# Weight rounding moved to GpSimd, half of y made within the slots, and another order after them

## The edit

On POOL a weight piece is scaled and given the rounding constant, and for all of w2 and the DVE half of w1 a second pass takes the constant away; DVE then clips in one pass where it had two. The transposes, divisions and the making of y for groups 0 and 1 go into slots 12, 18 and 19, its square and its largest value to slot 20. In the late rounds and behind them the orders change on PE, DVE, ACT and POOL: `turn_sums` of group 3 goes ahead of the last part of the first product, its evacuation and that of the second y go from ACT to DVE, `mean_h(0)` goes ahead of the last clips of w2, and on ACT `deviations(1, ...)` goes ahead of `squares(0, ...)`. At the start the mask row is spread by a matmul over 128 rows, and the idle matmuls are 8 and 2 where they were 5 and 5. Cut to its core:

```diff
-MEAN_SLOT = {2: 0, 17: 1}
-W1_DVE_SLOT = {16: 1, 18: 3, 20: 5, 21: 7}
-W1_ACT_SLOT = {15: 0, 17: 2, 19: 4, 21: 6}
-W2_ACT_SLOT = {1: 0, 3: 1, 5: 2, 9: 3, 11: 4, 13: 5}
-W2_DVE_SLOT = {8: 6, 12: 7}
+MEAN_SLOT = {0: 0, 15: 1}
+TURN_SLOT = {12: 0, 18: 1}
+Y_SLOT = {19: 0}
+Y_MAX_SLOT = 20
+W1_ACT_SLOT = {12: 0, 14: 2, 18: 4, 20: 6}
+W1_DVE_SLOT = {13: 1, 16: 3, 17: 5, 21: 7}
+W2_ACT_SLOT = {1: 0, 3: 1, 5: 2, 7: 3, 8: 4, 11: 5}
+W2_DVE_SLOT = {8: 6, 10: 7}
...
-WARM = 5
+WARM = (8, 2)
...
-        inv_turn = [bank[0:NPROD, 0:P // 2].bitcast(BF16) for bank in (ks[:, 1], mx[:, first_free + 1])]
+        inv_turn = [bank[0:NPROD, 0:P // 2].bitcast(BF16) for bank in (single, pv)]
...
                 def turn_sums(g):
                     pe.wait_ge(o_evac, g + 1)
+                    if g < 2:
+                        n, bank = max_use("turn", g)
+                        pe.wait_ge(mx_read, n - 1)
+                        turned = mx[:, bank]
+                    else:
+                        pe.wait_ge(*((inv_back, 1), (o_divided, 1))[g - 2])
+                        turned = single
...
                 def first_product(t, c):
                     pe.wait_ge(y_back, t + 1)
-                    pe.wait_ge(inv_back, t + 1)
...
                     for q in range(TT):
                         pe.matmul(f1_bank[t][c], y_t[:, t, q], w1q[q][:, 512 * c:512 * (c + 1)], start=(q == 0), stop=False)
+                    if c == 0:
+                        pe.wait_ge(inv_back, t + 1)
+                        pe.wait_ge(b1_spread, 16 * NPROD)
...
+                    if b in TURN_SLOT:
+                        turn_sums(TURN_SLOT[b])
+                    if b in Y_SLOT:
+                        make_y(Y_SLOT[b])
                 for r in LATE:
                     key_round(r)
                     if r == GROUPS * TT - TT - 1:
                         last_row_out()
-                    if r == GROUPS * TT - TT:
-                        turn_sums(0)
-                    if r == GROUPS * TT - TT + 1:
-                        make_y(0)
-                    if r == GROUPS * TT - 1:
+                    if r == GROUPS * TT - 3:
+                        turn_y(0)
+                    if r == GROUPS * TT - 2:
                         turn_inv(0)
                     values(r - 1, 0)
                     values(r - 1, 1)
-                    if r == GROUPS * TT - TT:
-                        turn_sums(1)
-                    if r == GROUPS * TT - TT + 2:
-                        turn_y(0)
-                turn_sums(2)
+                    if r == GROUPS * TT - 2:
+                        turn_sums(2)
...
                 first_product(0, 2)
+                turn_sums(GROUPS - 1)
                 first_product(0, 3)
-                turn_sums(GROUPS - 1)
                 make_y(1)
...
# DVE
                 def clip_weight(i, n):
-                    dve.tensor_scalar(part, raw[:, i, c, cols], -ROUND, 1.0, ALU.add, ALU.min).then_inc(w_cut[i], 1)
-                    dve.wait_ge(w_cut[i], n + 1 if i else c + 1)
-                    dve.tensor_scalar(part, part, -1.0, None, ALU.max).then_inc((w1_ready_dve, w2_ready)[i], 1)
+                    dve.tensor_scalar(w_quant[i][c][:, cols], raw[:, i, c, cols], 1.0, -1.0, ALU.min, ALU.max
+                                      ).then_inc((w1_ready_dve, w2_ready)[i], 1)
...
+                    if b in TURN_SLOT:
+                        divide(TURN_SLOT[b])
+                    if b in Y_SLOT:
+                        y_copy(0)
+                    if b == Y_MAX_SLOT:
+                        largest(0)
+                y_variance(0)
                 add_last_row()
-                clip_weight(1, 0)
-                divide(0)
-                divide(1)
-                clip_weight(1, 1)
-                clip_weight(1, 2)
-                largest(0)
                 quantise_y(0)
                 y_turn_evac(0)
                 inv_evac(0)
+                clip_weight(1, 0)
+                clip_weight(1, 1)
+                clip_weight(1, 2)
                 divide(2)
                 clip_weight(1, 3)
                 clip_weight(1, 4)
+                sums_evac(GROUPS - 1)
...
                 divide(GROUPS - 1)
+                clip_weight(1, 5)
+                y_copy(1)
                 largest(1)
+                y_variance(1)
                 quantise_y(1)
                 y_turn_evac(1)
                 inv_evac(1)
-                clip_weight(1, 5)
-                clip_weight(1, 6)
                 mean_h(0)
                 centre(0, 0)
                 centre(0, 1)
                 shift(0)
                 largest_h(0)
+                clip_weight(1, 6)
                 clip_weight(1, 7)
                 mean_h(1)
...
# ACT
+                    if b == Y_MAX_SLOT:
+                        y_squares(0)
...
-                silu(0, 0)
-                sums_evac(GROUPS - 1)
-                silu(0, 1)
-                silu(0, 2)
-                silu(0, 3)
-                y_evac(1)
+                silu(0, 0, 1)
+                silu(0, 2, 3)
                 y_squares(1)
...
                 gelu(1, 0)
                 gelu(1, 1)
+                deviations(1, 0)
+                deviations(1, 1)
                 squares(0, 0)
                 squares(0, 1)
-                deviations(1, 0)
-                deviations(1, 1)
                 h_turn_evac(0, 0)
                 h_turn_evac(0, 1)
...
# POOL
                 def scale_weight(i, n):
-                    pool.wait_ge(wscale_ready[i], 1)
                     for p in range(PIECES):
-                        pool.tensor_scalar(piece(i, n, p), piece(i, n, p), wstat[:, i, 2:3], ROUND, ALU.mult, ALU.add
-                                           ).then_inc(w_scaled[i], 1)
+                        scaled = pool.tensor_scalar(piece(i, n, p), piece(i, n, p), wstat[:, i, 2:3], ROUND, ALU.mult, ALU.add)
+                        scaled.then_inc(w1_scaled if i == n % 2 == 0 else w_step, 1)
+
+                def shift_weight(i, n):
+                    for p in range(PIECES):
+                        shifted[0] += 1
+                        pool.wait_ge(w_step, shifted[0])
+                        pool.tensor_scalar(piece(i, n, p), piece(i, n, p), 1.0, -ROUND, ALU.mult, ALU.add
+                                           ).then_inc(w_shifted[i], 1)
...
+                pool.wait_ge(wscale_ready[0], 1)
                 for n in range(2 * WCH):
                     scale_weight(0, n)
+                    if n % 2:
+                        shift_weight(0, n)
+                pool.wait_ge(wscale_ready[1], 1)
+                for n in range(2 * WCH):
+                    scale_weight(1, n)
+                    shift_weight(1, n)
+                    if n == 3:
+                        y_root(0)
+                y_root(1)
                 pool.wait_ge(b2_loaded, 16)
...
                 for k in range(CT):
                     add = pool.tensor_tensor(xs[:, k], xs[:, k], b2_all[:], ALU.add)
                 add.then_inc(x_added, 1)
-
-                for n in range(2 * WCH):
-                    scale_weight(1, n)
```

More of the change, by code:

```diff
@@ L77, in max_uses @@
         uses.append(("max", b + LEAD))
-        for slots, name in ((K_SLOT, "k"), (ROW_SLOT, "row"), (MEAN_SLOT, "mean")):
+        for slots, name in ((K_SLOT, "k"), (ROW_SLOT, "row"), (MEAN_SLOT, "mean"), (TURN_SLOT, "turn"), (Y_SLOT, "y")):
             if b in slots:
@@ L111, in build @@
         xs = sb("xs", [P, CT, T])
-        mask_row, row_mask = sb("mask_row", [1, T]), sb("row_mask", [P, T])
+        mask_rows, row_mask = sb("mask_rows", [P, T]), sb("row_mask", [P, T])
         wqk_in = sb("wqk_in", [P, GROUPS, 2, CT, P])
@@ L152, in build @@
         y_quant = raw[:, 0, 3, 0:T]
-        y_junk = raw[:, 0, 3, T:2 * T]
         w2q = [chunk.rearrange("p (k t) -> p k t", t=T) for chunk in w_quant[1]]
@@ L173, in build @@
         single = ks[:, 2]
-        o_turn = single.rearrange("p (k i d e) -> p k i d e", k=TT, i=GH, d=DH)
         y_rows = y_quant_turn = single
-        inv_turn = [bank[0:NPROD, 0:P // 2].bitcast(BF16) for bank in (ks[:, 1], mx[:, first_free + 1])]
+        inv_turn = [bank[0:NPROD, 0:P // 2].bitcast(BF16) for bank in (single, pv)]
         prod = [pv[:], single]
@@ L191, in build @@
         abs_summed, mean_step, wscale_ready = ([sem(f"{n}{i}") for i in range(2)] for n in ("abs_summed", "mean_step", "wscale_ready"))
-        w_scaled, w_cut = ([sem(f"{n}{i}") for i in range(2)] for n in ("w_scaled", "w_cut"))
+        w1_scaled, w_shifted, w_step = sem("w1_scaled"), [sem(f"w{i + 1}_shifted") for i in range(2)], sem("w_step")
         w1_ready_act, w1_ready_dve, w2_ready = sem("w1_ready_act"), sem("w1_ready_dve"), sem("w2_ready")
+        mask_cleared = sem("mask_cleared")
         abs_summed_dve = sem("abs_summed_dve")
@@ L406, in turn_sums @@
                     pe.wait_ge(o_evac, g + 1)
[L407 to L410, removed]
-                    else:
```

(117 more changed lines are left out.)

## What the kernel has to compute

```python
# attention: per batch element x is (256, 512); 16 heads of 16
att = einsum('bhqd,bhkd->bhqk', Q, K) / sqrt(16) + b[0]
att = softmax(att * m + (1 - m) * -1e30)
y = einsum('bhqk,bhkd->bhqd', att, V)            # back to (b, 256, 512)

def act_quant(x):                                # per row
    scale = 127 / clip(max(abs(x)), 1e-5)
    return clip(round(x * scale), -128, 127) / scale
def weight_quant(w):                             # one mean for the whole weight
    scale = 1 / clip(mean(abs(w)), 1e-5)
    return clip(round(w * scale), -1, 1) / scale
def bitlinear(x, w, b):
    return act_quant(rms_norm(x)) @ weight_quant(w).T + b

h = silu(bitlinear(y, w1, b1))                   # (256, 2048)
h = layer_norm(gelu(h), ln_g, ln_b)
out = x + bitlinear(h, w2, b2)                   # (256, 512)
```

## Where the time went without the edit

| | before |
|---|---|
| time, median of 3 runs | 146.4 us (145.93 to 146.53) |
| the profiled execution: its own time, its span | 146.9 us, 144.8 us |
| spans of the eight cores | 143.4 to 144.8 us |
| PE busy | 123.7 us (85%) |
| DVE busy | 95.4 us (66%) |
| ACT busy | 88.8 us (61%) |
| POOL busy | 41.1 us (28%) |
| granted PE clock, mean per core | 0.960 to 0.975 |

### Its profile

One profiled execution on the slowest core, in us unless ns is written; L12 is line 12 of the kernel. 1 busy time (PEld: TensorE's weight loads), 2 busy tenths in 40 slices (PEclk: granted clock), 3 DMA queues, 4 the chain that ended last, 5 costly groups with the idle time before them and its releaser, 6 DMA issues.

```text
span 144.8 us, 2069 instructions; the slowest of 8 cores (143.4 to 144.8 us)
## 1 busy us (share of the span) xinstructions
PE 123.7 (85%) x761; PEld 49.0 (34%) x761; DVE 95.4 (66%) x149; ACT 88.8 (61%) x146; POOL 41.1 (28%) x63
## 2 busy tenths in 40 slices
PE   6999999999999999999899899599729806688891
PEld 2243443434323332333332353233413202144450
DVE  4112669767658766399979968754169799559912
ACT  0031479618748549486879867676492999838130
POOL 8000000000699300150089970100010500698000
PEclk9999999999999999999999999999999965899999
DMA  5699999999786000000000000000000000000011
GB/s 134 166 323 313 304 329 325 326 275 288 174 302 226 5 0 0 0 0 7 0 0 0 5 6 1 0 5 0 0 0 0 0 2 0 2 0 0 5 72 72
DMA packets 4796, 13.28 MB, mean 92 GB/s; under 512 B 673, under 2 KB 689, under 8 KB 4018
## 3 DMA queue, kind: packets, MB, share of 16 engines
q1 hardware_dynamic: 4640, 13.14, 28.9%
q10 hardware_dynamic: 146, 0.00, 0.1%
HBM read 12.59 MB, written 0.52 MB: 91 GB/s over the span
## 4 chain that ended last, share of the span: by engine, by line
PE 58%; DVE 22%; ACT 9%; issue 6%; POOL 3%; DVEq 0%; ACTq 0%; POOLq 0%
PE mx L323 15%; DVE max_cols L627 8%; PE mx L297 6%; PE pv L399 6%; PE ks L285 5%; PE ks L487 3%; PE ks L335 3%; PE mx L456 3%; PE ks L480 2%; DVE k_rows L802 2%; PE ks L456 2%; PE ks L309 2%; PE ks L414 2%; DVE raw L670 2%; DVE hstat L808 2%
## 5 line engine op out<-in xcount | busy, mean ns | idle before, releaser
L627 DVE TENSOR_REDUCE max_cols<-mx 128x2 f32<-128x1024 f32 x32 | 38.5, 1221 | 12.4 <-PE mx L323 12.2
L1054 POOL TENSOR_SCALAR raw<-raw,wstat 128x512 f32<-128x512 f32 x32 | 23.9, 767 | 43.2 <-DVE wstat L658 43.2
L323 PE MATMUL mx<-k_rows,q_rows 32*128 32x512 f32 x128 | 32.7, 637 | 1.5 <-DVE max_cols L627 1.3
L905 ACT ACTIVATE probs<-ks 128x512 f32<-128x512 f32 x44 | 23.9, 597 | 11.2 <-PE ks L335 11.2
L335 PE MATMUL ks<-q_rows,k_rows 32*128 32x512 f32 x88 | 28.3, 638 | 0.0
L399 PE MATMUL pv<-probs,vone 128*32 128x256 f32 x256 | 19.2, 389 | 0.2 <-ACT o_sums L919 0.2
L487 PE MATMUL ks<-zeros 128*128 128x512 bf16 x31 | 11.6, 522 | 6.8 <-ACT k_rows L981 5.6
L885 ACT ACTIVATE spare<-raw 128x1024 bf16<-128x1024 f32 x14 | 14.6, 1049 | 0.0
L323 PEld LDWEIGHTS mx<-k_rows,q_rows 32*128 32x128 f32 x128 | 9.3, 183 | 14.4 <-issue 8.0
L399 PEld LDWEIGHTS pv<-probs,vone 128*32 128x32 f32 x256 | 5.7, 108 | 18.0 <-issue 10.6
L867 ACT ACTIVATE q_rows<-ks,row_consts 128x512 f32<-128x512 f32 x4 | 2.8, 688 | 13.1 <-PE ks L285 13.1
(11 more groups left out here) (155 smaller groups left out, 186.5 us busy)
## 6 DMA issues: line engine op xcount, KB each, us to landing
raw<-w SPq DMA_DIRECT2D x8, 1024.0 KB, 18.1
wqk_in<-wqk SPq DMA_DIRECT2D x4, 256.0 KB, 9.8
g_all<-ln_g SPq DMA_DIRECT2D x1, 1024.0 KB, 18.0
b_all<-ln_b SPq DMA_DIRECT2D x1, 1024.0 KB, 19.8
xs<-x SPq DMA_DIRECT2D x2, 256.0 KB, 5.4
out<-raw SPq DMA_DIRECT2D x2, 256.0 KB, 2.0
wv_in<-wv SPq DMA_DIRECT2D x1, 256.0 KB, 7.0
b_all<-b SPq DMA_DIRECT2D x1, 256.0 KB, 15.1
```

The source lines that it names most:

```text
L323: mm = pe.matmul(mx[:, bank + b], q_rows[lane(j), g, P * i:P * (i + 1)], k_rows[lane(j), g], start=True, stop=True)
L627: dve.tensor_reduce(cols, mx[:, bank:bank + 2], AX, ALU.max, negate=True).then_inc(mx_read, 1)
L905: act.activation(probs[:, r % ROUNDS, j], ks[:, bank], ACT.Exp).then_inc(ks_read, 1)
L1054: pool.tensor_scalar(piece(i, n, p), piece(i, n, p), wstat[:, i, 2:3], ROUND, ALU.mult, ALU.add).then_inc(w_scaled[i], 1)
```

## Timing with the edit

New time over old: 1.0102, so slower.

| | before | after |
|---|---|---|
| time, median of 4 runs | 146.47 us (145.93 to 146.84) | 148.12 us (146.79 to 148.95) |
| the profiled execution: time, span | 146.9, 144.8 us | 148.24, 146.4 us |
| spans of the eight cores | 143.4 to 144.8 us | 143.9 to 146.4 us |
| PE, DVE, ACT, POOL busy | 123.7, 95.4, 88.8, 41.1 us | 125.7, 94.9, 86.9, 54.1 us |
| granted PE clock, mean per core | 0.960 to 0.975 | 0.941 to 0.953 |

The ratio is 1.0102, 95% interval 1.0059 to 1.0145: slower by 1.0%, where 144.3 us was forecast.

The account below looks back on a forecast made before the run. PE bounds the slots, then waits for DVE; ACT, DVE and POOL chains bound the end. 3.0 us won ahead, gelu about 5 us earlier, 3 us given back: 146.4 - 2.1 gives 144.3 us, range 142.6 to 146.3.

Parts of the forecast that it names:

- The slots grow by 2.0 us of TensorE: Slots: three moved transpose sets add 2.0 us of PE; a dropped 0.80 us clip pass and fewer waits leave 0.5 us.
- The late rounds gain 2.8 us: Late rounds: 2.0 us of transposes and most of PE's 1.73 us wait go, less 0.9 us of exp waits; 2.3 net.
- The second y comes 0.7 us sooner: Behind the first product: last sums turned one part earlier, divide hidden under PE's work; total gain reaches 3.0 us.
- The mean that stood behind two clips goes ahead: ACT's deviations waited 2.91 us for this mean; moved ahead, it lets the second tile's gelu end about 5 us earlier.
- The deviations ahead of the squares, and two clips, give back 3 us: Last chains: 2 x 1.13 us of deviations first, POOL's queue before the second norm, and 0.5 us of DVE clips.
- The new start is worth 0.3 us at most: Program start: the new start was claimed to gain no more than 0.3 us.
- its way to slower, 147.5 us: Slots stretch by 2 us plus bank waits, deviations cost 2.3 us with DVE slowed by POOL; slower had chance 0.10.

## Afterwards

### Why the kernel became slower, and where the prediction went wrong

The forecast was 144.3 us, 2.1 us faster; measured were 148.12 us against 146.47 us.

**The main cause of the slower time is the order on ScalarE**: the second tile's deviations ahead of the first tile's squares. With the squares put back ahead of them and nothing else changed, the new kernel took 145.02 us, 3.1 us less, of which 2.0 us lie in the stages that the order can reach. With that order alone put into the old kernel it took 149.71 us, 3.1 us more than 146.57, and 2.8 us of that lie in those stages. The mechanism is a queue on GpSimd. It takes the first tile's root, for which it needs the squares, then waits for VectorE's scale, quantises one piece, and only then does the second tile's root that VectorE's last long chain waits for. Counted from the second tile's mean, ScalarE's deviations were done 1.7 us sooner and the squares 2.7 us later than with the squares first, and nobody could use the deviations before the squares were through: from that mean to the tile's shift it took 8.6 us and not 6.5. The longer wait costs a second time. In the old kernel with the order alone, TensorE waited 3.88 us on the slowest core where it had waited 1.65, its granted clock was 0.50 behind the wait and not 1.00, its four transposes took 1.11 us where they take 0.66 us, and the next stage, from the shift to the quantisation, grew from 6.4 to 7.0 us. The Trainium skill, "TensorE: Matmul & The Clock Gate", section "HAM oscillation — how this bites in real kernels", describes a kernel in which a long wait of TensorE brings the lower clock, so that the next work starts slow; the trace agrees.

This order was in the forecast, at about the price that it has. So it is why the kernel is slower, and not why the forecast missed: what failed are the gains that were set against it. Against the forecast the stretch up to the second tile's mean cost 3.0 us more and the slots 2.2 us more (medians of the cores).

Point by point:

- *The slots grow by 2.0 us of TensorE and give most of it back, so the last group's keys start 0.5 us later.* Wrong in size. The stretch from the first burst of keys to the adding of the last row of maxima grew by 2.7 us, from 50.7 to 53.3. TensorE was busy 1.3 us longer in it and idle 1.4 us longer (core 1 of both kernels), so its own work is at most half of it; with the moved transposes done twice over, three more sets of 0.66 us each, the stretch grew by another 0.7 us only (here and in the next run the squares were put back, which leaves the stretch at 53.3). Part of the rest is that ScalarE's last clip of w1 and the squares of y stood ahead of the exps of slot 21, and the last row waits behind those: with that clip one slot later the stretch was 52.3 us and not 53.3. TensorE's waits for VectorE's maxima rose from 1.0 to 2.3 us, where the forecast had some of them go. Each moved transposition uses a bank of the pair that the maxima alternate in. That this made the waits is read from the traces; no run took it apart.
- *The late rounds gain 2.8 us.* Right: 13.7 us became 10.5. The wait of 1.73 us for the quantised y is gone.
- *The second y comes 0.7 us sooner.* Right: 11.3 us became 10.4.
- *The mean that stood behind two clips goes ahead, and the second gelu ends about 5 us earlier.* Wrong, and the largest miss. It counted 3 us brought from ahead and 2 us won here. The stretch from the quantisation of the second tile's y to the second tile's mean grew by 1.0 us, from 14.3 to 15.3, where it was to shrink by 2. The first tile's mean did come sooner, 3.4 us behind that quantisation and not 4.6. It would have been 2.2 us, as it was with GpSimd's addition of b2 to x moved back: this addition now ran beside VectorE's small operations, and the inverse scale, which stands ahead of the mean, was turned 1.1 us later. And what was won there met a wait that the forecast has not: ScalarE's silu of the second tile, which had waited for nothing, now waits 2.0 us (median of the cores) for that tile's first product. The product was late by the same addition, and TensorE's clock stood at its lower level (granted 0.51 from 109 to 111 us on the slowest core). With the addition moved back the stretch took 13.0 us and the kernel 146.93 us. With eight more idle matmuls ahead, the product took 4.8 us and not 5.9 (medians, from the start of its first matmul to the start of its last; 5.6 us in the old kernel, where nothing waited for it), and the stretch 13.5 us; that kernel's time, 147.98 us, doesn't tell it from the changed kernel's.
- *The deviations ahead of the squares, and two clips, give back 3 us.* The mechanism is right, and the size about: the stages give 2.4 us (medians), the two runs 3.1 us each. But the 0.5 us for VectorE's two clips was not paid: VectorE stood idle 1.81 us between them and the second tile's mean, as the gelu it needs had not ended. And the whole was set against a 5 us gain that wasn't there.
- *The new start is worth 0.3 us at most.* Wrong for most cores. The first burst of keys came at 29.6 us and not 31.3 (median), yet on the slowest core at 31.8 us and not 32.0. Before, the projections began at 7.5 us on all eight cores. After, they began between 6.2 and 8.5 us, and on the slowest core the idle matmuls had ended and TensorE waited 1.08 us for the mask row, whose load now starts 1 us later, behind the clearing of its rows on VectorE. The first projection then took 1.77 us there, and 1.02 us on the other seven. The time is that of the slowest core, and the runs spread from 146.79 to 148.95 us, where they had from 145.93 to 146.84. No run put the start back, so its share in the time stays open.

Put together for the two slowest cores, stage by stage: 0.2 us less at the start, 2.7 more in the slots, 4.0 less from there to the second y, 0.8 more to the second tile's mean and 2.2 more to its shift add up to 1.5 us more, and the two spans, 144.8 and 146.4 us, differ by as much before rounding.

The forecast's sums hold but for two small things. Five less three leaves 2.0 us and not 2.1, and its way to slower, 147.5 us, doesn't follow from the amounts named for it. It named the two things that came, longer slots with waits for banks and the order on ScalarE, and gave slower a chance of 0.10.

### What to carry to other kernels

Before an operation is moved ahead on one engine, follow its result to the engine that takes it: if that engine's program does something else first, which waits for what was pushed back, the swap only costs. A gain in a stage where several chains run side by side is bounded by the next chain, so look up in the trace when each of them ends before adding it to the sum. And a wait made longer in front of TensorE may cost twice, once as itself and once as clock.

### What the runs showed of the hardware

- VectorE's operation on 128 x 3 elements took 1.11 us while GpSimd added two SBUF tensors, and 0.22 us when GpSimd stood still; the one on 128 x 512 took 0.71 us against 0.49. The same addition left VectorE's operations on 128 x 1 in that stretch at 0.17 to 0.21 us. The Trainium skill, "SBUF — State Buffer", section "Who interferes with whom", says that VectorE and GpSimd share one pair of ports, and that of two instructions that use the pair the one that comes first holds it until it ends. The trace agrees: the small operation was stretched by 0.89 us, within one of GpSimd's additions of 1.3 us, and others beside it were not.
- TensorE's clock has two levels, 1.2 and 2.4 GHz. At a granted clock of 0.51, three bf16 matmuls of 128 x 512 took 1.49 us, and at 1.00 they took 0.81 us. The clock by slices of the profile page, in tenths, for the kernel before and the one after (the slowest core of each), shows one low stretch before and three after. Ahead of them TensorE had waited 5.58 us before, and 3.02, 3.72 and 2.63 us after. Waits of 1.65 us (before) and 1.86 us (with the squares put back) at the place of the last one were not followed by the lower clock:

```profile
PEclk9999999999999999999999999999999965899999
```

```profile
PEclk9999999999999999999999999999986975768999
```
